# Counts summed beside the row sums in one PSUM bank, node keys and slot numbers read from PSUM

## The chip, the core and the metric

One core of one Trainium2 chip runs the whole program in one launch. The metric is the device time in microseconds (us), the median of several executions. The engines are TensorE (PE, with its weight loads shown as PEld), VectorE (DVE), ScalarE (ACT), GpSimd (POOL) and SyncE (SP). POOL issues every indirect DMA of this kernel.

## The reference

The input is x (6250 nodes x 256) and 100,000 edges (src, dst). The part that matters here is the graph convolution:

```
h = layernorm(x)
agg_in[n]  = sum over edges with dst == n of h[src]     # direction 0
agg_out[n] = sum over edges with src == n of h[dst]     # direction 1
mean[n]    = agg[n] / max(count of edges of n, 1)
```

The two means go through folded weights into a GRU gate step, which gives x + h'. After that a router picks 2 of 6 experts per node, and each expert is a three-layer network; its outputs are added into the result. The convolution's linear maps are folded into the gate weights, so the sums run over rows of h itself. A node without edges gets no bias, for which the kernel keeps a flag per node.

## The kernel before

**Stages.** The program runs in this order:

1. Rank: DVE and PE rank the edges of direction 0 by destination bucket (128 nodes make a bucket; there are 49 buckets).
2. First sort (about 125 to 472 us): 512 tiles of 128 edges of direction 0 are sorted on PE, in 32 turns of 4 groups of 4 tiles. For each tile DVE makes a row word (L995, 128 columns) and DVE or ACT makes a step column (788 float16 values: on DVE L998, on ACT L615); PE multiplies them in four 393-column matmuls (L1640). DVE makes 2 of the 4 step columns of a group. Meanwhile POOL scatters the other 272 tiles of direction 0 by indirect DMA (L402). The scattered list is read back (SP, L521), and `decode_rows(0)` on DVE (L1034 to L1048) turns both parts into gather rows.
3. Direction 0 (about 503 to 1569 us): POOL gathers the 128 table rows of each of 782 tiles by indirect DMA (L441) into a ring of 16 slots in SBUF. PE sums them bucket by bucket (`bucket_sum`, L1695). During the first 8 buckets DVE and PE also rank the edges of direction 1 (`place_keys`, L965 and L1613); during the rest PE also sorts direction 1 (5 groups of 4 tiles per bucket, `later_groups`), with DVE making one step column of four and ACT three.
4. Direction 1 (about 1569 to 2584 us): 782 gathers again (ring of 32 slots), `bucket_sum`, and behind each bucket the gate step, the router and the stores.
5. Experts (about 2644 us to the end): POOL gathers tokens and adds results (L458, L469).

**A bucket's sum.** A table row is stored as float16 high part (256 columns) and low part (256 columns, scaled by 2048). `first_onehots` and `more_onehots` on DVE make, for each batch of 4 slots, a one-hot matrix that says which of the bucket's 128 nodes each gathered row belongs to: `tensor_tensor(is_equal)` of `receiver` and `node_key`, both in SBUF, 512 columns (L1094 in direction 0, L1409 in direction 1). `node_key` is made once per bucket (L1085, L1397). For each slot PE runs one 512-column matmul into the bank `sums[k]` (L1716) and one 1-column matmul with `ones_col` into the bank `counts[k]` (L1717). A wait on `rows_landed` (through SP, L529) stands ahead of each batch, and the last matmul of a batch frees its ring slots (`slot_done`), on which POOL waits before it gathers into them again. In direction 0 two banks alternate (k = j % 2); in direction 1 only k = 0 is used. A batch that holds edges of two buckets is visited for both, so there are 244 visits of 4 slots in a direction, 976 slots for 49 buckets or about 20 per bucket, while POOL gathers each of the 782 tiles once, about 16 per bucket.

**A bucket's mean.** On `bucket_done` DVE takes the reciprocal of the count (L1114 to L1118, or L1211 to L1217). ACT scales the high half into `hi_mean` (L607). DVE adds the scaled low half (L1121 or L1221, `scalar_tensor_tensor`), which raises `evac_done`. In direction 0 ACT then stores the mean to memory (`spill_mean`, L634); DVE waits for `evac_done` before it makes further one-hots. `mean_a` waits on DVE for an earlier store of the same buffer (`spill_landed`).

**Order.** All queues are written out by hand, with semaphores between them; each engine runs its own list in order. In direction 0 DVE's list for a bucket is: first one-hot, 3 sort groups (or a part of the ranking), mean of the bucket before, remaining one-hots, 2 sort groups (or the next part of the ranking).

Of the kernel before, what the change touches and what calls it, by code (L numbers as in the profile page):

```python
# [42 lines left out]
KEY = 256  # L43
SORTED_TILES = 512
# [50 lines left out]
def gnn_moe_program(nc, x, edges, w, out, table, lists, means, routed):  # L95
    ctx = ExitStack()
    with ctx:
# [41 lines left out]
        def twin_sb(name, shape):  # L139
# [44 lines left out]
        node_key = sb("node_key", [P, 2, P], F32)  # L184

        decode_work = [carve("live", [NS], I32) for _ in range(3)]
        at["live"] = max(at["live"], LIVE + WIDE_RING * D)
        gather_row_0 = carve("live", [NS], I32)
        receiver_0 = carve("live", [NS])
        assert at["live"] - 2 * NS >= LIVE + WIDE_RING * D  # L190
# [26 lines left out]
        hi_mean = sb("hi_mean", [P, D], F32)  # L217
# [94 lines left out]
                 "node_onehot_used key_ready node_onehot_ready bucket_done inv_ready hi_mean_ready "  # L312
# [17 lines left out]
        sums, counts = (banks[4], banks[6]), (banks[5], banks[7])  # L330
# [19 lines left out]
        def _(pool):  # L350
# [81 lines left out]
            for d in range(2):  # L432
                pool.wait_ge(S["decoded"], 2 * d + 1)
                for i in range(TILES):
# [4 lines left out]
                    if i % BATCH == 0 and i >= ring_slots[d]:  # L439
                        pool.wait_ge(S["slot_done"], d * NS + i + BATCH - ring_slots[d])  # L440
                    g.indirect_dma_start(  # L441
                        out=rings[d][:, i % ring_slots[d], :], out_offset=None, in_=table[:],
# [97 lines left out]
        def _(act):  # L540
# [93 lines left out]
            def spill_mean(j, k):  # L634
                hi_mean_step(j + 1, k)
# [13 lines left out]
            def bucket_columns(r, n_, limit=None):  # L649
# [3 lines left out]
                spill_mean(r * TURN + (SORT_BUCKET + n_ - 1), (n_ + 1) % 2)  # L653
# [59 lines left out]
            def out_mean(r, o):  # L713
                hi_mean_step(r * 2 + (BUCKETS + o + 1), 0)
# [147 lines left out]
        def _(v):  # L862
# [130 lines left out]
            def sort_step(d, t, i, words, slots):  # L993
# [3 lines left out]
                if i not in (LATER_ACT_TILES if d else ACT_TILES):  # L997
                    ins = e.tensor_scalar(slots, iota_cols[:], slot_of[d][:, bass.ds(t, 1)], 2.0,  # L998
                                          ALU.is_le, ALU.mult)
                ins.then_inc(S["sort_ready"], 1)  # L1000

            def later_groups(r, first, last):
                for g in range(first, last):
                    v.wait_ge(S["sort_used"], r * (sum(BURST) * TURN) + (SORT_GROUPS + g + 1))
                    v.sem_inc(S["turn"], 1)
                    for i in range(GROUP):
                        buf = g % SETS * GROUP + i
                        sort_step(1, r * (sum(BURST) * TURN * GROUP) + (g * GROUP + i), i, row_word[:, buf, :],
                                  slot_step[:, buf, :])
# [42 lines left out]
            def decode_receivers(d):  # L1052
                s2 = decode_rooms[d][2]
                v.wait_ge(S["owners_summed"], d + 1)
# [7 lines left out]
            def first_groups(first, last):  # L1062
                with v.Fori(first, last) as r:
                    for g_ in range(SETS):
                        v.wait_ge(S["sort_used"], r * SETS + (g_ + 1))
                        v.sem_inc(S["turn"], 1)
                        for i in range(GROUP):
                            k = g_ * GROUP + i
                            sort_step(0, r * SORT_BUFS + k, i, row_word[:, k, :], slot_step[:, k, :])
# [41 lines left out]
            def bucket_mean(d, j, k, dest):  # L1111

                v.wait_ge(S["bucket_done"], j + (d * BUCKETS + 1))
                e.tensor_scalar(has_edge[:, bass.ds(j, 1)], counts[k][:, 0:1], 1.0, None, ALU.min)  # L1114
                e.tensor_scalar(inv_count[:, 0:1], counts[k][:, 0:1], 1.0, LO_SCALE, ALU.max, ALU.mult
                                ).then_inc(S["inv_step"], 1)
                v.wait_ge(S["inv_step"], j + (d * BUCKETS + 1))
                e.reciprocal(inv_count[:, 1:2], inv_count[:, 0:1]).then_inc(S["inv_ready"], 1)  # L1118
# [923 lines left out]
```

## Time and profile before

| what | us |
|---|---|
| median of 3 runs | 3040.43 (3040.27 to 3041.02) |
| profiled execution, its own time | 3047.64 |
| its span, first to last instruction | 3045.6 |
| POOL busy | 2136.2 (70%) |
| PE busy | 2501.0 (82%) |
| DVE busy | 1771.6 (58%) |
| ACT busy | 1213.4 (40%) |

The profile shows one execution. A group row names the line, the engine, the operation, output<-input, the number of instructions, their busy time and mean duration in ns, and the idle time of the engine just before them with what ended it. "issue" is time for which the profile shows no one that was waited for. A row of the timeline begins with start and duration in us.

### The profile page before, as it was taken

The page shows a single profiled execution, that of the slowest core. Times are in us where ns is not written, and L with a number is a line of the kernel's source. Part 1 is how long each engine was busy: PE and PEld are TensorE (multiplying, and loading weights), DVE is VectorE, ACT ScalarE, POOL GpSimd, SP SyncE. Part 2 cuts the span into 40 slices and gives each one's busy share as a digit, 9 for nine tenths or more (in the row PEclk, how much of TensorE's full clock was granted, in tenths as well). Part 3 has the DMA queues.
Part 4 walks back from the last instruction along what each step waited for, and adds up shares of the span by engine and source line. Part 5 has one row for each costly group of instructions (what it writes and reads, how often), then busy time and mean ns, then how long its engine had stood idle before and what let it go on. Part 6 is the DMA issues. An engine that isn't in the chain of part 4 may idle for free. (4 is left out here: it accounts for less than half of the span.)

```text
span 3045.6 us, 60812 instructions
## 1 busy us (share of the span) xinstructions
PE 2501.0 (82%) x14509; PEld 1546.6 (51%) x14510; DVE 1771.6 (58%) x5419; ACT 1213.4 (40%) x1940; POOL 2136.2 (70%) x2101
## 2 busy tenths in 40 slices
PE   5899994667899998988958887888788887599895
PEld 2355552223445454544525555555555555377774
DVE  8877775765555555555635666667576766522221
ACT  6377770005666666666601111111111211044443
POOL 0377776765777777777777777777777777267875
PEclk9999997878999999999968999999899999599998
DMA  5011101335333333333334444444444444135553
GB/s 170 10 35 38 50 18 51 100 88 158 106 107 108 105 106 101 107 107 106 109 112 122 130 130 128 123 126 126 129 129 126 128 124 120 41 62 80 79 79 52
DMA packets 176190, 298.86 MB, mean 98 GB/s; under 512 B 49731, under 2 KB 121412, under 8 KB 176070
## 3 DMA queue, kind: packets, MB, share of 16 engines
q0 software_dynamic: 104512, 234.02, 29.6%
q10 hardware_dynamic: 49718, 41.41, 4.3%
q1 hardware_dynamic: 21840, 22.20, 2.3%
q14 instruction: 89, 0.73, 0.1%
q8 instruction: 31, 0.51, 0.1%
HBM read 255.56 MB, written 41.91 MB: 98 GB/s over the span
## 5 line engine op out<-in xcount | busy, mean ns | idle before, releaser
L441 POOL DMA_INDIRECT ring<-split_rows,live x782 | 784.5, 1003 | 289.1 <-issue 233.2
L441 POOL DMA_INDIRECT over<-split_rows,gather_row x782 | 774.8, 991 | 238.5 <-issue 231.3
L1640 PE MATMUL bank<-over,over 128*128 128x393 f16 x5184 | 897.8, 333 | 15.7 <-ACT over L615 15.7
L1640 PEld LDWEIGHTS bank<-over,over 128*128 128x128 f16 x5184 | 505.3, 99 | 385.0 <-ACT over L615 16.7
L615 ACT ACTIVATE over<-live,live 128x788 f16<-128x788 f16 x588 | 504.0, 938 | 258.4 <-PE bank L1640 175.5
L402 POOL DMA_INDIRECT list<-sort,sort x272 | 283.0, 1040 | 204.7 <-DVE sort L979 114.8
L1716 PE MATMUL bank<-over,dense 128*128 x976 | 290.9, 401 | 159.2 <-SPq L529 87.4
L1716 PE MATMUL bank<-ring,dense 128*128 x976 | 288.3, 403 | 115.0 <-SPq L529 70.3
L1717 PE MATMUL bank<-ones_col,dense 128*128 128x1 f16 x1952 | 331.8, 170 | 0.0
L995 DVE TENSOR_SCALAR over<-iota_cols,live,live 128x128 f32<-128x128 f16 x784 | 233.4, 350 | 139.6 <-PE bank L1640 139.4
L607 ACT ACTIVATE hi_mean<-bank,inv_count 128x256 f32<-128x256 f32 x98 | 46.5, 475 | 580.2 <-DVE inv_count L1118 323.7
L1716 PEld LDWEIGHTS bank<-over,dense 128*128 x976 | 98.7, 101 | 322.3 <-issue 241.1
L615 ACT ACTIVATE over<-live,sort 128x788 f16<-128x788 f16 x256 | 226.3, 942 | 69.7 <-PE bank L1640 68.3
L1716 PEld LDWEIGHTS bank<-ring,dense 128*128 x976 | 99.2, 102 | 265.7 <-issue 177.1
L1964 PE MATMUL bank<-over,over 128*128 128x256 f32 x864 | 207.2, 404 | 29.6 <-issue 29.2
L469 POOL DMA_INDIRECT out<-over,dense x108 | 175.0, 1620 | 76.6 <-issue 51.4
L1780 PE MATMUL bank<-dense,dense 128*128 128x256 f32 (+1 forms) x588 | 225.2, 383 | 0.0
L1094 DVE TENSOR_TENSOR dense<-live,node_key 128x512 f32 x244 | 169.0, 693 | 93.0 <-DVE dense L1121 37.7
L995 DVE TENSOR_SCALAR over<-iota_cols,sort,sort 128x128 f32<-128x128 f16 x512 | 163.1, 342 | 83.4 <-PE bank L1640 82.5
L1781 PE MATMUL bank<-w_gate_low,dense 128*128 128x256 f32 (+1 forms) x588 | 209.9, 357 | 0.0
L1782 PE MATMUL bank<-dense,dense 128*128 128x256 f32 (+1 forms) x588 | 207.3, 353 | 0.0
L1964 PEld LDWEIGHTS bank<-over,over 128*128 128x128 f32 x864 | 175.2, 204 | 59.5 <-issue 32.8
(305 smaller groups left out, 3518.7 us busy)
## 6 DMA issues: line engine op xcount, KB each, us to landing
norm<-in_x SPq DMA_DIRECT2D x20, 640.0 KB
ring<-split_rows,live POOLq DMA_INDIRECT x782
over<-split_rows,gather_row POOLq DMA_INDIRECT x782, 2.7
split_rows<-over SPq DMA_DIRECT2D x10, 640.0 KB, 3.4
dense<-in_x ACTq DMA_DIRECT2D x50, 128.0 KB, 2.2
dense<-in_edge_means ACTq DMA_DIRECT2D x50, 128.0 KB, 2.9
out<-dense ACTq DMA_DIRECT2D x25, 256.0 KB, 2.4
routed_rows<-dense ACTq DMA_DIRECT2D x25, 256.0 KB
```

The costliest lines, as they stand in the source:

```text
L402: g.indirect_dma_start(out=lists[0][:], out_offset=bass.IndirectOffsetOnAxis(ap=list_at[:, t_:t_ + 1], axis=0), in_=payload[:, 0, t_:t_ + ...
L441: g.indirect_dma_start(out=rings[d][:, i % ring_slots[d], :], out_offset=None, in_=table[:], in_offset=bass.IndirectOffsetOnAxis(ap=gather ...
L469: g.indirect_dma_start(out=out[:], out_offset=bass.IndirectOffsetOnAxis(ap=token[:, 2 * i + h:2 * i + h + 1], axis=0), in_=result[:, i % S ...
L615: a.activation(out_, iota_half, ACT.Sign, scale=-1.0, bias=slot_of[d][:, bass.ds(t, 1)]).then_inc(S["column_ready"], 1)
L995: ins = e.tensor_scalar(words, iota_cols[:, 0:P], row_of[d][:, bass.ds(t, 1)], pay_word[d][:, bass.ds(t, 1)], ALU.is_equal, ALU.mult)
L1640: ins = t.matmul(bank[h][:, 0:HS + 1], rows_(half), slots(h), start=False, stop=False, skip_group_check=True)
L1716: summed = t.matmul(sums[k][:, :], oh, rows, start=False, stop=False, skip_group_check=True)
L1717: ins = t.matmul(counts[k][:, 0:1], oh, ones_col[:], start=False, stop=False, skip_group_check=True)
L1780: t.matmul(o, a_hi, b_hi, start=first, stop=False, skip_group_check=True)
L1781: t.matmul(o, a_hi, b_lo, start=False, stop=False, skip_group_check=True)
L1782: return t.matmul(o, a_lo, b_hi, start=False, stop=last, skip_group_check=True)
L1964: ins = t.matmul(stream_bank[k][:, m * 2 * P:(m + 1) * 2 * P], w_stage[:, k, n_, c, m * P:m * P + P], right[:, k, c, :], start=(c == 0), s ...
```

## The change

- A ring slot grows from 512 to 528 float16 columns (`SLOT`); column 512 of each slot is set to 1.0 once by DVE (two memsets), and gathers write columns 0 to 511 as before.
- For each slot PE runs a 256-column matmul (high part) and a 257-column matmul (low part and the 1.0) into the same 257 columns of one bank. So high and low add up in PSUM, and the last column is the count. The 1-column count matmul of each slot is gone; each batch ends in one 1-column matmul of zeros that carries the semaphore. The bucket's clearing is one matmul of 257 columns and not two.
- The mean is one ACT instruction, from the bank straight to `mean_a_t` or `mean_b`. DVE's `scalar_tensor_tensor`, `hi_mean` and DVE's waits on ACT are gone. The wait for `spill_landed` moves from DVE to ACT. `inv_count` has two column pairs, one for each k.
- `node_key` lies in PSUM bank 5. A copy of the slot numbers (`iota_cols`) lies in bank 7 as float16; DVE makes it once after the second turn of the first sort, behind a new wait on `fold_done`.
- DVE's step columns (L998) read the slot numbers from bank 7 in the first sort from its third turn on, and in all of the later sort.

```diff
+SLOT = 2 * D + 16
...
-        ring = sb("ring", [P, RING, 2 * D], F16)
-        rings = (ring[:], over(region_at + 4 * LIVE, [WIDE_RING, 2 * D], F16))
+        ring = sb("ring", [P, RING, SLOT], F16)
+        rings = (ring[:], over(region_at + 4 * LIVE, [WIDE_RING, SLOT], F16))
...
-        sums, counts = (banks[4], banks[6]), (banks[5], banks[7])
+        sums = (banks[4][:, 0:D + 1], banks[6][:, 0:D + 1])
+        counts = (banks[4][:, D:D + 1], banks[6][:, D:D + 1])
+        node_key = banks[5][:, 0:2 * P].rearrange("p (a m) -> p a m", a=2)
+        iota_bank = banks[7].bitcast(F16)[:, 0:STEPS]
...
-            def hi_mean_step(q, k):
+            def mean_step(q, k, dest):
                 act.wait_ge(S["inv_ready"], q)
-                a.activation(hi_mean[:], sums[k][:, 0:D], ACT.Copy, scale=inv_count[:, 1:2]
-                             ).then_inc(S["hi_mean_ready"], 1)
+                a.activation(dest, sums[k][:, 0:D], ACT.Copy, scale=inv_count[:, 2 * k + 1:2 * k + 2]
+                             ).then_inc(S["evac_done"], 1)
...
-            def spill_mean(j, k):
-                hi_mean_step(j + 1, k)
+            def spill_mean(j, k, spilled=None):
+                act.wait_ge(spill_landed[k], (j // 2 if spilled is None else spilled) * 16 + 16)
+                act.sem_inc(S["turn"], 1)
+                mean_step(j + 1, k, mean_a_t[:, k, :])
...
-                    ins = e.tensor_scalar(slots, iota_cols[:], slot_of[d][:, bass.ds(t, 1)], 2.0,
+                    ins = e.tensor_scalar(slots, iota, slot_of[d][:, bass.ds(t, 1)], 2.0,
                                           ALU.is_le, ALU.mult)
...
-            first_groups(0, FIRST_TURNS)
+            first_groups(0, FIRST_TURNS, iota_cols[:])
             row_scales()
+            v.wait_ge(S["fold_done"], 2)
+            step(e.tensor_copy(banks[7][:, 0:STEPS // 2], iota_cols[:].bitcast(F32)))
+            e.memset(ring[:, :, 2 * D:2 * D + 1], 1.0)
...
-                first_groups(FIRST_TURNS + s_ * ROW_TURNS, FIRST_TURNS + (s_ + 1) * ROW_TURNS)
+                first_groups(FIRST_TURNS + s_ * ROW_TURNS, FIRST_TURNS + (s_ + 1) * ROW_TURNS, iota_bank)
...
-                v.wait_ge(S["inv_ready"], j + (d * BUCKETS + 1))
-                v.wait_ge(S["hi_mean_ready"], j + (d * BUCKETS + 1))
-                e.scalar_tensor_tensor(out=dest, in0=sums[k][:, D:2 * D], scalar=inv_count[:, 1:2],
-                                       in1=hi_mean[:], op0=ALU.mult, op1=ALU.add).then_inc(S["evac_done"], 1)
...
-                v.wait_ge(S["evac_done"], j + 3)
-                v.sem_inc(S["turn"], 1)
...
-                t.matmul(sums[k][:, :], zeros16[:, 0:P], zeros16[:], start=True, stop=False,
-                         skip_group_check=True)
-                t.matmul(counts[k][:, 0:1], zeros16[:, 0:P], ones_col[:], start=True, stop=False,
+                t.matmul(sums[k], zeros16[:, 0:P], zeros16[:, 0:D + 1], start=True, stop=False,
                          skip_group_check=True)
...
-                        summed = t.matmul(sums[k][:, :], oh, rows, start=False, stop=False, skip_group_check=True)
-                        ins = t.matmul(counts[k][:, 0:1], oh, ones_col[:], start=False, stop=False,
-                                       skip_group_check=True)
+                        t.matmul(sums[k][:, 0:D], oh, high, start=False, stop=False, skip_group_check=True)
+                        ins = t.matmul(sums[k], oh, low, start=False, stop=False, skip_group_check=True)
                         if q == BATCH - 1 and frees:
-                            summed.then_inc(S["slot_done"], BATCH)
-                    ins.then_inc(S["node_onehot_used"], 1)
+                            ins.then_inc(S["slot_done"], BATCH)
+                    t.matmul(counts[k], zeros16[:, 0:P], ones_col[:], start=False, stop=False,
+                             skip_group_check=True).then_inc(S["node_onehot_used"], 1)
```

## Rows read from the trace of the kernel before

**Rows 1.** Windows by stage: first sort, direction 0 from its sort on, direction 1

```profile
125.00:472.00 347.00, 345.15 (x2052) 200.24 (x2050) 263.52 (x801) 264.42 (x321) 262.89 (x253) 1.00 0.12 35
724.00:1569.00 845.00, 760.24 (x4827) 411.93 (x4826) 465.95 (x1378) 517.86 (x619) 644.46 (x642) 0.96 0.37 106
1569.00:2584.00 1015.00, 818.06 (x4891) 539.10 (x4890) 660.27 (x2365) 187.47 (x382) 776.42 (x796) 0.92 0.43 126
```

**Rows 2.** POOL's groups by line, windows 140:465, 724:1569, 1569:2584 and 2569:2579

```profile
L402 POOL DMA_INDIRECT list<-sort,sort x237 | 246.5, 1040 | 79.5 <-issue 79.5
...
L441 POOL DMA_INDIRECT ring<-split_rows,live x642 | 644.5, 1004 | 217.8 <-issue 193.0 <-PE bank L1716 24.8
...
L441 POOL DMA_INDIRECT over<-split_rows,gather_row x782 | 774.8, 991 | 238.5 <-issue 231.3 <-PE bank L1716 6.7 <-DVE gather_row L1048 0.5
...
L441 POOL DMA_INDIRECT over<-split_rows,gather_row x8 | 7.6, 949 | 2.4 <-issue 2.4
```

**Rows 3.** PE's longest waits for gathered rows, windows 724:1569 and 1569:2584

```profile
PE bank L1716 <- SPq L529: 66.3, 32, 6.3
...
PE bank L1716 <- SPq L529: 90.8, 50, 5.3
```

**Rows 4.** Timeline: the end of the scatter and the start of decoding

```profile
494.45 0.96 POOL L402 DMA_INDIRECT list<-sort,sort  x1 [0.30 <-issue]
...
499.91 0.26 DVE L1034 TENSOR_SCALAR live<-bank 128x96 f32<-128x96 f32 x1 [27.22 <-DMA sort<-list]
```

**Rows 5.** Timeline: one-hots beside gathers in direction 0

```profile
1009.28 3.13 DVE L1094 TENSOR_TENSOR dense<-live,node_key 128x512 f32 x4 [1.34 <-issue]
...
1009.35 1.44 POOL L441 DMA_INDIRECT ring<-split_rows,live  x1 [0.30 <-issue]
```

**Rows 6.** Timeline: a group of the first sort on DVE, beside a scatter

```profile
458.41 0.35 DVE L995 TENSOR_SCALAR over<-iota_cols,sort,sort 128x128 f32<-128x128 f16 x1 [0.77 <-PE bank L1640]
458.67 0.42 DVE L998 TENSOR_SCALAR over<-iota_cols,sort 128x788 f16<-128x788 f16 x1
...
458.80 1.12 POOL L402 DMA_INDIRECT list<-sort,sort  x1 [0.31 <-issue]
```

**Rows 7.** Timeline: two DVE instructions in progress as a gather starts, direction 1

```profile
1655.67 0.68 DVE L1204 TENSOR_TENSOR dense<-bank,dense 128x512 fp32r<-128x512 f32 x1
...
1656.10 0.95 POOL L441 DMA_INDIRECT over<-split_rows,gather_row  x1 [0.30 <-issue]
...
1631.87 0.42 DVE L1259 SCALAR_TENSOR_TENSOR dense<-dense,dense 128x256 f32<-128x256 f32 x1 [0.17 <-DVE dense L1255]
...
1632.02 1.09 POOL L441 DMA_INDIRECT over<-split_rows,gather_row  x1 [0.30 <-issue]
```

**Rows 8.** Timeline: PE over one bucket of direction 0 without a wait

```profile
951.75 0.38 PE L1716 MATMUL bank<-ring,dense 128*128 x1
...
951.99 0.38 PE L1716 MATMUL bank<-ring,dense 128*128 x1
...
971.29 0.38 PE L1716 MATMUL bank<-ring,dense 128*128 x1
```

**Rows 9.** 256-column matmuls: timeline of two, and a group of the page

```profile
2551.63 0.28 PE L1781 MATMUL bank<-w_gate_low,dense 128*128 128x256 f32 x1
2551.75 0.28 PE L1782 MATMUL bank<-dense,dense 128*128 128x256 f32 x1
...
L1964 PE MATMUL bank<-over,over 128*128 128x256 f32 x864 | 207.2, 404 | 29.6 <-issue 29.2 <-ACT over L826 0.4
```

**Rows 10.** Timeline: a mean in the ranking part of direction 0

```profile
610.12 0.16 DVE L1118 RECIPROCAL inv_count<-inv_count 128x1 f32<-128x1 f32 x1
...
610.90 0.48 DVE L1121 SCALAR_TENSOR_TENSOR dense<-bank,inv_count,hi_mean 128x256 f32<-128x256 f32 x1 [0.62 <-ACT hi_mean L607]
```

**Rows 11.** Groups of the page: step columns of the first sort, and a PSUM read

```profile
L998 DVE TENSOR_SCALAR over<-iota_cols,sort x256: 410/421/574, 123.6 to 462.2; 128x788 f16<-128x788 f16 x128
...
L970 DVE COPY_PREDICATED sort<-over,bank 128x784 f32<-128x784 uint16 x100 | 102.3, 1023 | 30.2 <-PE bank L1621 30.0
```

More of the change, by code:

```diff
@@ L441, in _ @@
                     g.indirect_dma_start(
-                        out=rings[d][:, i % ring_slots[d], :], out_offset=None, in_=table[:],
+                        out=rings[d][:, i % ring_slots[d], 0:2 * D], out_offset=None, in_=table[:],
                         in_offset=bass.IndirectOffsetOnAxis(ap=gather_row[d][:, i:i + 1], axis=0),
@@ L1053, in decode_receivers @@
                 s2 = decode_rooms[d][2]
+                if d == 1:
+                    e.memset(rings[1][:, :, 2 * D:2 * D + 1], 1.0)
                 v.wait_ge(S["owners_summed"], d + 1)
@@ L1060, in decode_receivers, with first_groups @@
                 v.wait_ge(S["decoded"], 2 * d + 2)
-            def first_groups(first, last):
+            def first_groups(first, last, iota):
                 with v.Fori(first, last) as r:
@@ L1109, in more_onehots, with mean_a @@
                         visit(b)
[L1111 to L1115, printed above, removed]
+            def mean_a(j, k):
+                v.wait_ge(S["bucket_done"], j + 1)
+                e.tensor_scalar(has_edge[:, bass.ds(j, 1)], counts[k], 1.0, None, ALU.min)
+                e.tensor_scalar(inv_count[:, 2 * k:2 * k + 1], counts[k], 1.0, LO_SCALE, ALU.max, ALU.mult
                                 ).then_inc(S["inv_step"], 1)
-                v.wait_ge(S["inv_step"], j + (d * BUCKETS + 1))
-                e.reciprocal(inv_count[:, 1:2], inv_count[:, 0:1]).then_inc(S["inv_ready"], 1)
-                v.wait_ge(S["inv_ready"], j + (d * BUCKETS + 1))
-                v.wait_ge(S["hi_mean_ready"], j + (d * BUCKETS + 1))
-                e.scalar_tensor_tensor(out=dest, in0=sums[k][:, D:2 * D], scalar=inv_count[:, 1:2],
-                                       in1=hi_mean[:], op0=ALU.mult, op1=ALU.add).then_inc(S["evac_done"], 1)
-            def mean_a(j, k, spilled):
-                v.wait_ge(spill_landed[k], spilled * 16 + 16)
-                v.sem_inc(S["turn"], 1)
-                bucket_mean(0, j, k, mean_a_t[:, k, :])
-                v.wait_ge(S["evac_done"], j + 3)
-                v.sem_inc(S["turn"], 1)
+                v.wait_ge(S["inv_step"], j + 1)
+                e.reciprocal(inv_count[:, 2 * k + 1:2 * k + 2], inv_count[:, 2 * k:2 * k + 1]).then_inc(S["inv_ready"], 1)
             def rank_bucket(j, before, after):
@@ L1135, in rank_bucket @@
                 if j:
[L1136 removed]
+                    mean_a(j - 1, (j - 1) % 2)
                 more_onehots(begun)
@@ L1210, in out_means @@
                 v.wait_ge(S["bucket_done"], j + (BUCKETS + 1))
-                e.tensor_scalar(inv_count[:, 0:1], counts[0][:, 0:1], 1.0, LO_SCALE, ALU.max, ALU.mult
+                e.tensor_scalar(inv_count[:, 0:1], counts[0], 1.0, LO_SCALE, ALU.max, ALU.mult
                                 ).then_inc(S["inv_step"], 1)
-                e.tensor_scalar(flags[:, 0:2, 1:2], counts[0][:, 0:1].rearrange("p (a o) -> p a o", o=1).to_broadcast([P, 2, 1]),
+                e.tensor_scalar(flags[:, 0:2, 1:2], counts[0].rearrange("p (a o) -> p a o", o=1).to_broadcast([P, 2, 1]),
                                 1.0, None, ALU.min)
@@ L1714, in visit @@
                         oh = hots[:, bass.ds(buf, 1), q * P:q * P + P].rearrange("p a m -> p (a m)")
-                        rows = batches[:, bass.ds(part, 1), q * 2 * D:(q + 1) * 2 * D].rearrange("p a m -> p (a m)")
-                        summed = t.matmul(sums[k][:, :], oh, rows, start=False, stop=False, skip_group_check=True)
-                        ins = t.matmul(counts[k][:, 0:1], oh, ones_col[:], start=False, stop=False,
-                                       skip_group_check=True)
+                        high = batches[:, bass.ds(part, 1), q * SLOT:q * SLOT + D].rearrange("p a m -> p (a m)")
+                        low = batches[:, bass.ds(part, 1), q * SLOT + D:q * SLOT + 2 * D + 1].rearrange("p a m -> p (a m)")
+                        t.matmul(sums[k][:, 0:D], oh, high, start=False, stop=False, skip_group_check=True)
+                        ins = t.matmul(sums[k], oh, low, start=False, stop=False, skip_group_check=True)
                         if q == BATCH - 1 and frees:
-                            summed.then_inc(S["slot_done"], BATCH)
-                    ins.then_inc(S["node_onehot_used"], 1)
+                            ins.then_inc(S["slot_done"], BATCH)
+                    t.matmul(counts[k], zeros16[:, 0:P], ones_col[:], start=False, stop=False,
+                             skip_group_check=True).then_inc(S["node_onehot_used"], 1)
                 with pe.If(hi > lo):
@@ L1728, in bucket_sum @@
                 visit(hi, False)
-                t.matmul(counts[k][:, 0:1], zeros16[:, 0:P], ones_col[:], start=False, stop=True,
+                t.matmul(counts[k], zeros16[:, 0:P], ones_col[:], start=False, stop=True,
                          skip_group_check=True).then_inc(S["bucket_done"], 1)
```

30 lines of the change are left out of this document (12 added, 18 removed).

## The prediction

> **What bounds the kernel now.** I read the windows by stage first, to see which engine has no room in each. In the first sort PE is busy 345.15 of 347 us, and its 2052 matmuls are a steady stream, 0.168 us each, 2.69 us per group of 16 [rows 1]. In the two directions no engine is full by busy time: PE is at 760 of 845 us and at 818 of 1015, POOL at 644 and 776, but POOL's share counts only the gathers.
>
> So POOL's groups come next. In direction 0 there are 642 gathers of 1004 ns, with 217.8 us idle before them, of which 193.0 is "issue" (0.30 us ahead of each) and 24.8 a wait for PE. In direction 1 there are 782 gathers of 991 ns with 231.3 us of issue and only 6.7 of PE [rows 2]. 1.004 + 0.301 is 1.305 us per tile, 20.9 us for a bucket's 16. POOL hardly waits for anybody: it gathers at its own pace from 724 to 2584 us, while PE waits for rows 66.3 and 90.8 us [rows 3]. POOL's pace sets the end of both directions.
>
> The next question is whether that pace is fixed. At the end of direction 1, with DVE nearly idle, a gather takes 949 ns [rows 2]. The excess is 55 ns x 642 = 35.3 us in direction 0 and 42 ns x 782 = 32.8 us in direction 1. The timelines show where it comes from. A gather that starts at 1009.35, while one-hots of L1094 (two SBUF inputs) are in progress, takes 1.44 us, 0.49 too long; the first one-hot, 3.13/4 = 0.78 us, ends at 1010.06, 0.71 after the gather's start [rows 5]. A scatter that starts at 458.80 takes 1.12 us; the step column L998 ends at 459.09 [rows 6]. Undisturbed it takes 0.96 [rows 4], so the excess is 0.16 and the overlap 0.29. L1259 (two SBUF inputs) ends 0.27 after a gather's start, which costs that gather 0.14 [rows 7]. In all three the excess is the overlap less 0.13 to 0.22 us. The control is L1204, which reads one PSUM and one SBUF input: it ends 0.25 us after a gather's start at 1656.10, and that gather keeps its 0.95 [rows 7]. Reading one input from PSUM is just what the change does to L1094, L1409 and most L998.
>
> The Trainium skill, page "SBUF — State Buffer", section "Who interferes with whom", says that a VectorE instruction with two SBUF inputs contends with a GpSimd instruction that reads SBUF, and one with at most one SBUF input, outside the two-port modes, does not. By that rule the whole excess under L1094 and L1409 would go; the sum below keeps some of it, and the trace agrees with the rule in L1204's 0.95 and L1259's 1.09.
>
> **The change, part by part.** The sum is made against the profiled execution (its own time 3047.64, span 3045.6) and taken off the median, 3040.43, as that execution is 7.2 us above it without a stage of its own to account for that.
>
> *Scatter.* 237 scatters of 1040 ns [rows 2] against 0.96 give 80 ns x 237 = 19 us. The scatter ends at 495.45 and decoding starts at 499.91 after waiting 27.22 us for the list [rows 4], so it sets the start of everything behind. From the third of 32 turns the step column reads PSUM; little excess stays: 18 us, bounds 0 and 19. The 27.2 us of wait is also the cover: PE's sort could end that much later at no cost, and 18 us earlier it still leaves about 9. How long is a step column from PSUM? L998 takes 421 ns for 788 columns from SBUF. The nearest row with a PSUM input is L970, 784 columns, 1023 ns [rows 11]; L1204 does 512 columns in 0.68 [rows 7]. So it lies between 0.42 and 1.03. DVE has 0.77 us idle in each group [rows 6] with two step columns in it, so up to 0.8 us a column nothing changes. I take 0.5 to 0.65, as the output is still float16 and L970 reads a second input and a mask.
>
> The same skill, page "VectorE: DVE Perf Modes", section "The perf-mode tier table (the rule you actually need)", speaks against the change: any PSUM operand caps a tensor_scalar at twice the base rate where float16 in SBUF gets four times. By it the column would be slower than L998's 421 ns, up to twice as long; no run yet shows which.
>
> *Mean in direction 0.* Today DVE issues the reciprocal at 610.12, waits 0.62 us for ACT and ends its sum at 611.38 [rows 10]: 1.1 us of DVE's queue, behind which stand the remaining one-hots. Where DVE and PE are the chain (ranking, 503 to 724 us, 7 means) that is 7 to 8 us; I take 8, bounds 0 and 12, the upper with the one-hots no longer held by `evac_done`. Later it is cover only. The spill wait moves to ACT, where the later step columns are queued behind it; the store it waits for was issued two buckets, some 40 us, earlier. If that cover were gone, ACT's columns, then PE's sort, would be late.
>
> *Direction 0 from its sort on.* POOL's floor is 16 x (0.949 + 0.305) = 20.06 us per bucket. PE, over one bucket without a wait, goes from 951.75 to 971.29, 19.54 us [rows 8], so PE has only 0.5 us left per bucket once POOL runs free, and some buckets hold more. Of 35.3 us I take 25, bounds 10 (PE takes most back) and 35.
>
> *Direction 1.* PE has 90.8 us of waits [rows 3], DVE is busy 660 of 1015. L1254, L1255 and L1259 keep two SBUF inputs. Of 32.8 us I take 27, bounds 15 and 33.
>
> *PE per slot.* Before, two starts of L1716 lie 0.24 us apart, the count included [rows 8]. After, there are 256 and 257 columns. Two 256-column matmuls start 0.12 us apart [rows 9], so 0.24 again. The other bound is L1964, 256 columns in 207.2/864 = 0.24 us each [rows 9], 0.48 a slot; its inputs are float32, one-hot and rows are float16, so I take 0.12. One zero matmul per batch more and one clearing less per bucket are some 0.15 us each and cancel: 0.
>
> *At nothing.* The bank's copy and the two memsets run once on DVE under the PE-bound sort, or in its wait; uncovered they would be about 2 us. `fold_done` is set by ACT copies that stand ahead of its step columns. The one-hots from PSUM go at L1204's pace, 0.68 for 512 columns against 0.78 now: no more DVE time. Slots of 528 columns move the same bytes, and the DMA engines are at 0.37 to 0.43 [rows 1].
>
> Sum: 18 + 8 + 25 + 27 = 78; 3040 - 78 = 2962 us. Bounds together: 25 to 99.
>
> **Rivals.** *A, the sum:* 2962, own range 2945 to 2980. Chance 0.66.
>
> *B, PE becomes the bound behind a faster POOL.* For it: 0.5 us of room in direction 0, and any wait of PE for DVE's one-hots then counts. Against: PE waits 157 us for rows in all. Direction 0 then gives 10 and direction 1 gives 15: 18 + 8 + 10 + 15 = 51, 2989 us. Chance 0.14.
>
> *C, the step column from PSUM goes at L970's pace.* Two columns take 1.2 us more per group, less 0.77 idle: 0.43 us x 120 groups = 52 us of sort, of which the 27 of waiting hide a part: decoding starts 25 us later and not 18 earlier; the other 60 of the sum stay. Gain 35: 3005 us. It decides above 0.8 us per column. Chance 0.08.
>
> *D, the change does not free POOL,* because it is not the second SBUF input that holds the gather. Against it stands L1204, for it that all these overlaps are read from coincidence in time. What is left is the mean, 8 us: 3032. Chance 0.06.
>
> *E, slower: the split slot costs PE 0.48 us.* A bucket has 20 slot visits, so 4.8 us more. Direction 0 becomes 19.54 + 4.8 = 24.3 against 20.9: 3.5 x 41 = 142 us more. Direction 1 pays 234 less 91 of wait, 143. With 26 back: about 3300 us. It turns slower above 0.24 + 1.33/20 = 0.31 us per slot. Chance 0.04. The last 0.02 is that nothing moves.
>
> **How the numbers follow.** The range, 2938 to 3000, reaches from just past the low end of the bounds (99 gained, 2941) over B to the near side of C; it holds 0.8 (A, B and a part of C), with D, E, the nothing case and most of C outside. The measurement tells a difference from 0.2%, 6 us. A, B, C and most of D are faster: 0.92. Same 0.03, slower 0.05.
>
> **What would show it.** In the profile after, L441's successor should be near 950 to 965 ns in both directions and the scatter near 965; decoding should begin near 482 us with 8 to 10 us of wait for the list; the step column from PSUM should be 0.5 to 0.65 us and PE's first sort as long as before; a slot should still be 0.22 to 0.24 us; PE's waits for rows should shrink to about 30 and 60 us. Gathers above 1.0 us would refute the main step (D), POOL waiting for PE tens of us more would be B, a step column of 0.9 us C, and a slot near 0.48 E.

## The result, and the profile after

The changed kernel takes 3069.32 us (median of 4 runs, 3060.74 to 3082.02) against 3040.72 before: a ratio of 1.0097 with an interval of 1.0062 to 1.0133. It is 1% slower where 2962 us were forecast. The profiled execution took 3082.02 us, its span is 3080.3, at the upper end of the runs; terms are therefore read from stages, not from the total.

The half of the forecast that speaks of DVE and POOL came in, but for the mean. Windows by stage, after (they answer to [rows 1]; start and end, length, busy us of PE, PEld, DVE, ACT and POOL, granted clock, DMA share, GB/s):

```profile
125.00:465.00 340.00, 338.55 (x2015) 196.75 (x2015) 293.29 (x789) 263.20 (x318) 255.96 (x258) 1.00 0.13 34
710.00:1590.00 880.00, 784.71 (x4990) 479.11 (x4988) 477.23 (x1323) 517.23 (x618) 611.82 (x642) 0.96 0.36 102
1590.00:2603.00 1013.00, 825.12 (x4991) 599.61 (x4991) 620.30 (x2275) 184.24 (x376) 746.55 (x797) 0.92 0.43 126
```

POOL's groups, after, windows 140:465, 710:1590 and the whole trace (they answer to [rows 2]):

```profile
L404 POOL DMA_INDIRECT list<-sort,sort x247 | 244.6, 990 | 80.7 <-issue 80.7
...
L443 POOL DMA_INDIRECT ring<-split_rows,live x642 | 612.4, 954 | 285.9 <-issue 183.7 <-PE bank L1710 102.2
L443 POOL DMA_INDIRECT over<-split_rows,gather_row x782 | 744.2, 952 | 266.4 <-issue 226.9 <-PE bank L1710 39.5
```

A gather takes 954 and 952 ns and no longer 1004 and 991: the excess is all but gone. The scatter falls from 1040 to 990. But POOL now waits for PE, 102.2 and 39.5 us where it waited 24.8 and 6.7. The 642 gathers of the sort part need 880 us and not 845.

The timeline of the start of decoding, after (it answers to [rows 4]):

```profile
479.53 0.96 POOL L404 DMA_INDIRECT list<-sort,sort  x1 [0.30 <-issue]
485.03 0.26 DVE L1039 TENSOR_SCALAR live<-bank 128x96 f32<-128x96 f32 x1 [13.33 <-DMA sort<-list]
```

The step columns, after, by the view of one line (minimum, median and maximum in ns, first and last start; it answers to [rows 11]):

```profile
L1003 DVE TENSOR_SCALAR over<-bank,sort x240: 609/623/635, 143.7 to 461.2; 128x788 f16<-128x788 f16 x120
L1003 DVE TENSOR_SCALAR over<-iota_cols,sort x16: 416/419/421, 122.4 to 138.2; 128x788 f16<-128x788 f16 x16
```

The step column from PSUM costs 0.62 us, 1.5 times the 0.42 from SBUF and inside the 0.5 to 0.65 taken, and PE's first sort is as dense as before (338.55 of 340). Decoding starts 14.9 us earlier, at 485.03.

PE's waits in the two directions, after (they answer to [rows 3]):

```profile
PE bank L1709 <- issue: 67.3, 91, 1.1
PE bank L1709 <- SPq L531: 18.0, 25, 3.1
...
PE bank L1709 <- issue: 110.6, 160, 0.9
PE bank L1709 <- SPq L531: 32.7, 35, 5.1
```

PE waits for rows 18.0 and 32.7 us in place of 66.3 and 90.8. What took their room is "issue": PE idle, 0.7 us at a time, with no one named that it waited for. The same rows before, in the windows of [rows 3]:

```profile
PE bank L1716 <- issue: 17.2, 52, 0.5
...
PE bank L1716 <- issue: 67.3, 139, 0.7
```

By stage, the profiled execution after the change begins decoding 15 us earlier than the one before, needs 35 us more in direction 0's sort part and 2 us less for the gathers of direction 1 (1010.8 from first to last start, 1013.0 before), and 17 us more from the last of these to the first gather of the experts (78.5 against 61.6): PE's last slot starts 30 us behind the last gather where it was 8.

The timeline shows where PE idles. First a visit with another behind it in the same bucket, before; then the same after, with two slots from ahead of it in that bucket (starts and durations in us):

```profile
954.10 0.39 PE L1716 MATMUL bank<-ring,dense 128*128 x1 [0.28 <-issue]
954.32 0.17 PE L1717 MATMUL bank<-ones_col,dense 128*128 128x1 f16 x1
954.35 0.38 PE L1716 MATMUL bank<-ring,dense 128*128 x1
...
954.83 0.38 PE L1716 MATMUL bank<-ring,dense 128*128 x1
...
955.64 0.39 PE L1716 MATMUL bank<-ring,dense 128*128 x1 [0.43 <-issue]
```

```profile
1017.52 0.27 PE L1709 MATMUL bank<-ring,dense 128*128 x1
...
1017.74 0.27 PE L1709 MATMUL bank<-ring,dense 128*128 x1
...
1021.03 0.28 PE L1709 MATMUL bank<-ring,dense 128*128 x1 [0.75 <-issue]
1021.21 0.28 PE L1710 MATMUL bank<-ring,dense 128*128 x1
1021.36 0.28 PE L1709 MATMUL bank<-ring,dense 128*128 x1
...
1021.93 0.28 PE L1709 MATMUL bank<-ring,dense 128*128 x1
...
1023.13 0.28 PE L1709 MATMUL bank<-ring,dense 128*128 x1 [0.79 <-issue]
```

A visit of 4 slots that stands behind another one took 1.54 us and now takes 2.10 (medians in direction 1: 1.62 and 2.07). Two things grew: a slot from 0.24 us to 0.30 (three steps took 0.73 us from 954.10 to 954.83, and 0.90 from 1021.03 to 1021.93), and the gap behind the fourth. A visit issued behind a sort group, when PE's array still has work queued, is another matter: there two slots start 0.22 us apart after the change (1017.52 and 1017.74), as the forecast took it. What lies between is PE's own instruction stream. The rows of the lines of the slot's matmuls, with the stream's address computations (PEldq FUSED_REGOPS), before and after:

```profile
L1716 PEldq FUSED_REGOPS  x2440: 47/74/179, 522.8 to 2590.1; - x188
```

```profile
L1709 PEldq FUSED_REGOPS  x2440: 42/79/179, 508.8 to 2631.2; - x188
L1710 PEldq FUSED_REGOPS  x1952: 46/46/51, 509.2 to 2631.3; - x196
```

Each matmul whose operand moves with the ring slot needs its address computed ahead of it by an instruction of the same stream. Before, the count matmul used the address of the one-hot that was already there and a fixed `ones_col`, so it had none. After, the low half has an address of its own: 1952 computations more, 4 per visit.

Where they count is seen from the loop's own instructions, which stand in the same stream between two visits. The first of them (ALU_OP, on the line of the loop), in the visits shown above (view of that line, windows 954:955.5 before and 1021:1023 after):

```profile
L1724 PEldq ALU_OP  x1: 32/32/32, 954.6 to 954.6; - x1
```

```profile
L1717 PEldq ALU_OP  x1: 32/32/32, 1022.1 to 1022.1; - x1
```

It starts 0.5 us behind the visit's first matmul before, and 1.0 us behind it after. From it to the first matmul of the next visit it is 1.1 us in both. Over the visits of direction 1 that follow one another with an "issue" gap, the medians of the two parts are 0.50 and 1.08 us before, 1.03 and 1.07 after. So the loop's instructions cost what they did, but they start half a microsecond later, when the array has hardly any work left to cover them.

### The profile page after: what moved, and what is told of

Same layout as the page of the kernel before. It is cut to its first block and busy times, and to the rows that moved or that the text cites. A ratio compares the mean times of both kernels' runs of the same rounds, so it can differ in the third digit from the quotient of the medians.

```text
span 3080.3 us, 63272 instructions
## 1 busy us (share of the span) xinstructions
PE 2546.0 (83%) x14899; PEld 1699.0 (55%) x14900; DVE 1795.2 (58%) x5324; ACT 1213.0 (39%) x1940; POOL 2055.6 (67%) x2101
## 5 line engine op out<-in xcount | busy, mean ns | idle before, releaser
L443 POOL DMA_INDIRECT ring<-split_rows,live x782 | 748.8, 958 | 361.3 <-issue 222.7
L443 POOL DMA_INDIRECT over<-split_rows,gather_row x782 | 744.2, 952 | 266.4 <-issue 226.9
L1709 PE MATMUL bank<-over,dense 128*128 x976 | 299.5, 311 | 156.7 <-issue 115.6
L404 POOL DMA_INDIRECT list<-sort,sort x272 | 271.1, 997 | 201.7 <-DVE sort L984 113.6
L1709 PE MATMUL bank<-ring,dense 128*128 x976 | 275.8, 296 | 118.1 <-issue 75.0
L1710 PE MATMUL bank<-over,dense 128*128 x976 | 301.2, 312 | 0.0
L1710 PE MATMUL bank<-ring,dense 128*128 x976 | 277.8, 298 | 0.0
L1773 PE MATMUL bank<-dense,dense 128*128 128x256 f32 (+1 forms) x588 | 216.7, 369 | 0.0
L1104 DVE TENSOR_TENSOR dense<-live,bank 128x512 f32 x244 | 167.6, 688 | 80.4 <-issue 38.6
L1774 PE MATMUL bank<-w_gate_low,dense 128*128 128x256 f32 (+1 forms) x588 | 202.7, 345 | 0.0
L1775 PE MATMUL bank<-dense,dense 128*128 128x256 f32 (+1 forms) x588 | 201.5, 343 | 0.0
```

The source lines that it names most:

```text
L404: g.indirect_dma_start(out=lists[0][:], out_offset=bass.IndirectOffsetOnAxis(ap=list_at[:, t_:t_ + 1], axis=0), in_=payload[:, 0, t_:t_ + ...
L443: g.indirect_dma_start(out=rings[d][:, i % ring_slots[d], 0:2 * D], out_offset=None, in_=table[:], in_offset=bass.IndirectOffsetOnAxis(ap= ...
L1709: t.matmul(sums[k][:, 0:D], oh, high, start=False, stop=False, skip_group_check=True)
L1710: ins = t.matmul(sums[k], oh, low, start=False, stop=False, skip_group_check=True)
L1773: t.matmul(o, a_hi, b_hi, start=first, stop=False, skip_group_check=True)
L1774: t.matmul(o, a_hi, b_lo, start=False, stop=False, skip_group_check=True)
```

## The experiments

Times are medians of 4 runs (10 for e8 and e12), ratios against the kernel before on the same chip, whose median was 3039.8 to 3041.3 us there. "Theory S" is that PE's instruction stream sets the length of a visit that follows another one and so has become the bound; "rival M" that it is the array's work, two matmuls of 256 columns with a weight load each instead of one of 512.

**e1: the low half from a fixed address.**

```diff
-low = batches[:, bass.ds(part, 1), q * SLOT + D:q * SLOT + 2 * D + 1].rearrange("p a m -> p (a m)")
+low = zeros16[:, 0:D + 1]
```

> The changed kernel, with the low-half matmul reading a constant tile at a fixed address and not the ring slot (the low half and the counts are left out of the sums). It has the same matmuls, columns and weight loads, but four address computations fewer per visit on PE's instruction stream. Theory S (PE's instruction stream, not its array, sets the length of a visit that follows another one): such a visit falls from 2.10 to 1.6 or 1.7 us, POOL's waits for PE nearly vanish, and the time is 2960 to 2995 us. Rival M (two matmuls of 256 columns with a weight load each are dearer than one of 512): visits stay at 2.1 and the time at 3055 to 3080 us.

Measured: 2961.65 us (2960.29 to 2962.86), ratio 0.9743 (0.9723 to 0.9763). The matmuls and columns are those of the changed kernel; only the 1952 address computations are gone, and with them 107.7 us. The two parts of a visit are 0.49 and 1.08 us again (medians of direction 1). The clock is no part of it: the later sort groups and the gate's products kept PE busy 904 us here and 903 in the changed kernel. Gathers of direction 0's sort part, window 703:1514:

```profile
L443 POOL DMA_INDIRECT ring<-split_rows,live x640 | 612.4, 957 | 199.3 <-issue 192.5 <-PE bank L1710 6.7
```

POOL waits 6.7 us for PE there, not 102.2. Rival M is refuted.

**e2: one column at a moving address.**

```diff
-low = batches[:, bass.ds(part, 1), q * SLOT + D:q * SLOT + 2 * D + 1].rearrange("p a m -> p (a m)")
+one = batches[:, bass.ds(part, 1), q * SLOT + 2 * D:q * SLOT + 2 * D + 1].rearrange("p a m -> p (a m)")
...
-ins = t.matmul(sums[k], oh, low, start=False, stop=False, skip_group_check=True)
+ins = t.matmul(counts[k], oh, one, start=False, stop=False, skip_group_check=True)
```

> The changed kernel, with the low-half matmul cut to its last column, the 1.0 of the ring slot (the low half is left out of the sums, the counts are kept). It keeps the address computation and the weight load and drops 256 of the columns. Theory S: nothing is won, visits stay at 2.0 to 2.1 us and the time at 3045 to 3080 us. Rival M: the columns were the cost, visits fall to 1.5 or 1.6 us and the time to 2960 to 2995 us.

Measured: 3195.05 us (3192.13 to 3206.39), ratio 1.0507 (1.0484 to 1.0529). Visits are as long as in the changed kernel (median 2.08 us in direction 1 against 2.07) though 256 of each slot's 513 columns are gone. That again refutes M, and not by the lower clock alone: 132 of these visits ran at 2.4 GHz (their 256-column matmuls took 0.28 us) with a median of 2.07 us, 101 at 1.2 GHz (0.39 us) with 2.11. The time is 115 us above the upper end that S expected. The windows (direction 0's sort part; direction 1 and its end), and below them the row of the address computations:

```profile
720.00:1649.00 929.00, 808.09 (x4986) 479.75 (x4985) 476.10 (x1319) 516.36 (x617) 609.93 (x641) 0.86 0.34 97
1650.00:2804.00 1154.00, 906.17 (x5258) 687.79 (x5258) 674.37 (x2528) 192.17 (x395) 746.77 (x799) 0.75 0.38 112
```

```profile
L1710 PEldq FUSED_REGOPS  x1952: 46/46/51, 510.9 to 2752.9; - x196
```

The granted clock was 0.86 and 0.75, so more of the later sort groups and of the gate's products ran at 1.2 GHz: the first kept PE busy 611 us in place of 546, the second 419 in place of 357. These 127 us match what e2 is slower than the changed kernel (125.7). An address computation took the same 46 ns at the lower clock. By the Trainium skill, page "TensorE: Matmul & The Clock Gate", section "Wait — 56ns, not 53.3ns?", PE's sequencer runs at 1.2 GHz whatever the array does; the 46 ns of both kernels agree.

**e3: the same address computations in the kernel before.** The count's column comes from a small tile of ones at a moving address.

```diff
+ones_ring = sb("ones_ring", [P, 8, 4], F16)
...
-ins = t.matmul(counts[k][:, 0:1], oh, ones_col[:], start=False, stop=False,
+one = ones_ring[:, bass.ds(part, 1), q:q + 1].rearrange("p a m -> p (a m)")
+ins = t.matmul(counts[k][:, 0:1], oh, one, start=False, stop=False,
```

> The kernel before, with the count matmul's one column of 1.0 read from a small tile at an address that moves with the ring slot, so that PE's stream has four address computations more per visit and its array has the same work. Theory S: a visit behind another goes from 1.54 to about 2.05 us, PE becomes the bound of both directions, and the time is 3060 to 3095 us (without the changed kernel's gain in the scatter). Rival M: nothing changes, 3040 us.

Measured: 3091.30 us (3089.86 to 3093.77), ratio 1.0168 (1.0146 to 1.0190). The array's work is that of the kernel before; 1952 computations of 46 ns in PE's stream cost 51 us, and the median visit behind another one goes to 2.06 us in direction 1 from 1.62 (its two parts to 1.03 and 1.06). The changed kernel stands 22 us better, which is near its gain in the scatter (14.9).

**e4: the changed kernel with the node keys in SBUF.**

```diff
-node_key = banks[5][:, 0:2 * P].rearrange("p (a m) -> p a m", a=2)
+node_key = sb("node_key", [P, 2, P], F32)
```

> The changed kernel with node_key back in SBUF. If PE sets the pace of both directions (theory S or rival M), POOL's gathers go back to about 1.00 us and the time stays at 3055 to 3085 us, as POOL only waits less for PE. If POOL's pace still counts, the excess of some 60 us comes back on top and the time is 3100 us or more.

Measured: 3080.07 us (3069.29 to 3092.08), ratio 1.0139 (1.0098 to 1.0179). Its interval overlaps the changed kernel's, while its gathers go back to 988 and 986 ns:

```profile
L443 POOL DMA_INDIRECT ring<-split_rows,live x782 | 772.8, 988 | 336.9 <-issue 223.0 <-PE bank L1710 106.4 <-DVE live L1053 7.5
L443 POOL DMA_INDIRECT over<-split_rows,gather_row x782 | 771.2, 986 | 238.1 <-issue 232.9 <-PE bank L1710 5.2
```

So with PE as the bound, what POOL gained turned into waiting for PE: 39.5 us in direction 1 after the change, 5.2 here.

**e5: the edits of e1 and e4 together.**

```diff
-node_key = banks[5][:, 0:2 * P].rearrange("p (a m) -> p a m", a=2)
+node_key = sb("node_key", [P, 2, P], F32)
...
+low = zeros16[:, 0:D + 1]
```

> The kernel of e1_low_constant (low half from a constant tile, so low half and counts are left out of the sums) with node_key back in SBUF. With PE's instruction stream light, POOL sets the pace again, so here the port's release must show: gathers at 0.985 us and not at 0.957, about 30 ns on 1424 of them, and 3000 to 3015 us against 2962. If the release is worth nothing even then, 2962 as e1.

Measured: 3013.36 us (3006.86 to 3018.68), ratio 0.9910 (0.9894 to 0.9927). Against e1 the keys in SBUF cost 51.7 us: this is what the release of the gathers from the keys is worth when PE has room. It is not quite the quantity that the forecast put at 25 + 27, as the gathers of e5 (994 and 983 ns) are already shorter than those before (1003 and 991).

**e6: the kernel before with the first sort's step columns from PSUM alone.**

```diff
+v.wait_ge(S["fold_done"], 2)
+step(e.tensor_copy(banks[7][:, 0:STEPS // 2], iota_cols[:].bitcast(F32)))
...
-first_groups(FIRST_TURNS + s_ * ROW_TURNS, FIRST_TURNS + (s_ + 1) * ROW_TURNS)
+first_groups(FIRST_TURNS + s_ * ROW_TURNS, FIRST_TURNS + (s_ + 1) * ROW_TURNS, iota_bank)
```

> The kernel before, with only the step columns of the first sort (from its third turn) made from slot numbers in PSUM. The scatter should run as in the changed kernel (1.00 and not 1.04 us each), decoding should begin some 15 us earlier, nothing else should move: 3022 to 3028 us. If PE's first sort is held up by the slower step column (the prediction's rival C), 3040 us or more.

Measured: 3030.04 us (3024.63 to 3032.32), ratio 0.9957 (0.9941 to 0.9974), 13 us faster by the ratio and so a little short of the range expected. Decoding starts at 487.55, 12.4 us earlier than before. This part is worth its gain by itself.

**e7: another order on PE.** In direction 0 the first visit of a bucket runs ahead of the third sort group and not behind it.

```diff
+with pe.If(hi > lo):
+    visit(lo, True)
+middle()
-with pe.If(hi > lo):
-    with pe.Fori(lo, hi) as b:
+with pe.If(hi > lo + 1):
+    with pe.Fori(lo + 1, hi) as b:
         visit(b, True)
...
+cut = max(ends[0], ends[1] - 1)
-later_groups(r, ends[0], ends[1])
+later_groups(r, ends[0], cut)
...
+           middle=lambda: later_groups(r, cut, ends[1]))
```

> The changed kernel, with PE's order in direction 0 altered: the first visit of a bucket runs ahead of the third sort group and not behind it, so that one visit more per bucket is issued while the array is busy with a sort group and its address computations are hidden. The work is the same. Theory S: about 1 us less in each of 40 buckets, 3025 to 3045 us, and POOL waits less for PE. Rival M: the array's work is the same, 3055 to 3080 us.

Measured: 3013.68 us (3006.42 to 3020.48), ratio 0.9898 (0.9880 to 0.9916). It is 56 us better than the changed kernel with the same work. It won more than expected in direction 0, where POOL waits 51 us for PE in place of 131, and nothing in direction 1. Its gathers (minimum, median and maximum in ns, first and last start in us):

```profile
L443 POOL DMA_INDIRECT ring<-split_rows,live x782: 940/946/5865, 489.1 to 1518.5; - x196
L443 POOL DMA_INDIRECT over<-split_rows,gather_row x782: 940/946/1288, 1519.8 to 2543.2; - x196
```

From first to last start the gathers of direction 0 take 1029.4 us (1101.6 in the changed kernel, 1065.1 before), those of direction 1 1023.4.

**e8: the same idea in direction 1.** The gate's first 12 products run between a bucket's last two visits.

```diff
-bucket_sum(1, q * 2 + 2, ends=(lo, mid))
+bucket_sum(1, q * 2 + 2, ends=(lo, mid), between=lambda: rz_products(q, 2, 0))
...
-rz_products(r, o, 0)
+n_products(r, o, 0)
 turn_b(r, o)
-n_products(r, o, 0)
```

> e7_peel, and in direction 1 the first 12 products of the gate (rz, part 0) run between the last two visits of a bucket and not behind them. Theory S: about 1 us more off each of 46 buckets, 2985 to 3015 us. Rival M: as the changed kernel, 3055 to 3080 us; or the mean's latency, which the moved products covered, comes into the open and takes the gain back (3030 us).

Measured: 3050.59 us (3042.30 to 3055.01), ratio 1.0023 (1.0009 to 1.0036): 37 us worse than e7. The moved products had covered the way from the mean to the gate; without them PE waits for DVE's part of it, a wait that was not among e7's long ones:

```profile
PE bank L1783 <- DVE dense L1227: 63.8, 48, 1.9
```

**e9: e7 with a shorter stream per visit.**

```diff
 pe.wait_ge(S["node_onehot_ready"], at_ + (d * VISITS + 1))
 pe.wait_ge(S["rows_landed"], b + (d * BATCHES + 1))
-pe.sem_inc(S["turn"], 1)
```

> e7_peel, without the semaphore step that each visit issues on PE between its two waits and its first address computation, so that the second wait falls on that computation. The array's work is the same, PE's instruction stream is one instruction shorter per visit. Theory S: visits behind one another in direction 1 go from 2.07 to 1.90 or 1.95 us, 195 of them, 20 to 35 us in all: 2980 to 2995 us. Rival M, or a step that costs nothing: 3006 to 3020 us.

Measured: 2955.64 us (2953.88 to 2959.45), ratio 0.9729 (0.9709 to 0.9748). The visits shorten as expected, to a median of 1.91 us, but the gain of 58 us over e7 is twice what 195 visits x 0.17 us = 33 us explain. Direction 1 and its end, first e7, then e9:

```profile
1520.00:2618.00 1098.00, 883.14 (x5256) 640.50 (x5254) 670.64 (x2527) 192.15 (x395) 744.91 (x797) 0.90 0.40 118
```

```profile
1512.00:2552.00 1040.00, 841.04 (x5258) 613.87 (x5256) 676.48 (x2529) 192.37 (x395) 745.73 (x797) 0.95 0.42 124
```

The same matmuls kept PE busy 42 us less, at a granted clock of 0.95 against 0.90. A stream with shorter gaps thus came with a faster array. Which of the two comes first was not separated. The later sort groups and the gate products, whose work is the same, account for 13 us of the difference (897 us of PE in place of 910); some 12 of the 58 us are left without a measured cause. The gathers of direction 1 now take 981.8 us from first to last, against a floor of 782 x 1.254 = 980.6, an estimate from the undisturbed 0.949 and 0.305 between two gathers.

**e10: e9 with the router's matmuls between visits** of the odd buckets of direction 1 (`ranks` and `route` behind the first visit, `score` ahead of the last).

```diff
-ranks(q)
...
-route(q)
-bucket_sum(1, q * 2 + 3, ends=(mid, hi))
-score(q)
+def routed():
+    ranks(q)
+    route(q)
+bucket_sum(1, q * 2 + 3, ends=(mid, hi), middle=routed, between=lambda: score(q))
```

> e9_peel_no_step, and in the odd buckets of direction 1 the router's matmuls, whose inputs are ready early, run between the first and the second visit and before the last one and not around the sum. Theory S: up to two visits more are issued while the array is busy, 0.5 to 1.5 us in 23 buckets, 10 to 30 us less than e9. If a router matmul waits for ACT there as the moved gate products of e8 waited for DVE, nothing is won or some is lost: e9 or up to 15 us more.

Measured: 2956.78 us (2956.34 to 2961.78), ratio 0.9733 (0.9713 to 0.9754), as e9. In direction 1 POOL's floor was reached already (981.7 us here); nothing was left to win there.

**e11: the changed kernel with e9's edit alone.**

```diff
-pe.sem_inc(S["turn"], 1)
```

> The changed kernel without the semaphore step of each visit on PE, the order of its work untouched. Theory S: what e9 won over e7 in direction 1 (about 58 us, of which the shorter visits are 30 and the rest a higher granted clock) comes here too, and 0.15 us of some three visits in each of 40 buckets of direction 0, 10 to 20 us: 2985 to 3005 us. If e9's gain needed the altered order of direction 0, 3040 us or more.

Measured: 2991.47 us (2988.02 to 2993.75), ratio 0.9836 (0.9820 to 0.9853). One instruction fewer per visit turns the slower kernel into one that is 1.6% faster than the kernel before. The visits explain most of the 78 us won: the median falls by 0.17 us in 148 visits of direction 0 and by 0.18 in 195 of direction 1, 60 us, and the later sort groups and gate products keep PE busy 16 us less (887 in place of 903), at a higher granted clock (0.948 over the profiled execution, 0.927 in the changed kernel's).

**e12: the kernel before with the same edit.**

```diff
-pe.sem_inc(S["turn"], 1)
```

> The kernel before without the same semaphore step. There POOL sets the pace of both directions and PE waits 157 us for rows, so a shorter stream on PE should be worth nothing: 3030 to 3042 us. If PE's stream was already part of the bound before the change, 3015 us or less.

Measured: 3042.67 us (3037.49 to 3048.25), ratio 1.0004 (0.9994 to 1.0014): nothing (0.7 us above the range expected), although the median visit of direction 1 falls from 1.62 to 1.42 us. PE waits longer for rows (169.9 us in all, 157.7 before). Before the change the stream was not the bound.

## Why the prediction was wrong

**The gathers** (25 + 27 forecast): right in mechanism. They run at 952 to 954 ns. The trace of every gather that begins while a one-hot of direction 0's sort part is in progress shows it: 108 of them took 1.20 us on average before, 107 take 0.95 after, and with the keys back in SBUF (e5) 92 take 1.18. By the Trainium skill, page "SBUF — State Buffer", section "Who interferes with whom", a VectorE instruction with at most one SBUF input, outside the two-port modes, leaves GpSimd alone; one-hots from PSUM beside gathers of 0.95 us agree with it. The worth shows only where PE has room (e1). Rival D is refuted.

**The scatter** (18): 14.9. Some 30 ns of excess per scatter stay (990 against 960), 8 us in all. By the trace 5 of them fall on nine scatters that begin beside L899 (`low_rows`, both inputs in SBUF, 1.49 us), which the change left as it was. Rival C is refuted: 0.62 us per column, below the 0.8 from which it decides.

**The mean in direction 0** (8): nothing in the changed kernel. The ranking part takes 222.5 us from the first gather to the 141st, 221.5 before. DVE no longer waits for ACT, but it waits for PE in its place. In the bucket of [rows 10] the one-hot behind the mean waited until PE gave its buffer back, so the time that the mean took was no loss there; after the change a one-hot behind a mean waits so too. Timeline of DVE, before, then after:

```profile
612.30 2.19 DVE L1094 TENSOR_TENSOR dense<-live,node_key 128x512 f32 x3 [0.91 <-PE bank L1717]
```

```profile
598.66 0.17 DVE L1128 RECIPROCAL inv_count<-inv_count 128x1 f32<-128x1 f32 x1
599.46 0.69 DVE L1104 TENSOR_TENSOR dense<-live,bank 128x512 f32 x1 [0.63 <-PE bank L1713]
```

And DVE waits 10 us more for the matmuls of the ranking. Its waits in the ranking part, before (window 503:724), then after (488:710):

```profile
DVE sort L970 <- PE bank L1621: 22.2, 6, 4.6
DVE dense L1121 <- ACT hi_mean L607: 15.4, 8, 10.7
...
DVE over L920 <- PE bank L1599: 6.4, 4, 3.4
```

```profile
DVE sort L975 <- PE bank L1615: 27.5, 6, 4.8
...
DVE over L925 <- PE bank L1593: 11.2, 4, 4.9
```

In e1 these two waits are 22.0 and 6.8 us, and the ranking part takes 212.7. So the term came in once PE's stream was light; what of these 9 us is the mean's and what the gathers' was not separated.

**PE per slot** (0): this step failed, and it carries the miss. It priced a slot by the array alone, from two starts 0.24 us apart that were issued behind a sort group, and took the cadence of two 256-column matmuls at fixed addresses for the rest (L1781 has no address computation in the whole trace). For visits issued so, that holds (0.22). For a visit behind another one it does not: there the low half's address computations lengthen the stream, 1.54 to 2.10 us per visit. In 148 visits of direction 0 and 195 of direction 1 nothing stands between a visit and the next. The argument that 0.5 us per bucket were left on PE was thus spent three times over by three such visits per bucket, 1.7 us. e1 takes the computations out and gives 2961.65 us, 0.35 from the forecast: this term was worth 107.7 us and not 0. That e1 meets the forecast so closely is partly luck. By stage its profiled execution stands 14 us better than the one before up to decoding (18 forecast), 9 in the ranking part (8), 31 in direction 0's sort part (25) and 28 in direction 1 (27): the four terms were off by 1 to 6 us, and their errors cancel in part. (These two executions differ by 87 us, the medians by 78.)

**Rivals.** What happened is B's mechanism, PE becoming the bound behind a faster POOL, but the price came from a dearer slot, as in E, at 0.56 us per visit and by the stream and not by the columns. B alone was held to 2989, because it took PE's work as unchanged; E to 3300, because its bound was a row of float32 columns. The point from which E turned the sign was put at 0.31 us per slot, which is 1.33 us more per bucket; three visits that are 0.56 us longer make 1.7, which lies beyond it.

The rows that could have told it stood in the trace of before: PE's bucket of [rows 8], read closely, has "issue" gaps of 0.28 and 0.43 us ahead of two visits, for which the profile names no one that was waited for, and L1716 has 2440 address computations where L1717 has none.

## What to carry to other kernels

Splitting a matmul at a moving address costs not only columns but an address computation in the engine's stream. Ask for each matmul in a dynamic loop whether it has a new address and whether the array still has queued work while the stream computes it; price the loop by the start of one iteration to the start of the next, not by the cadence inside. When an engine at its own pace is released, ask what the next bound is. Here it was another engine's instruction stream, and taking a single instruction from it (e9, e11) or issuing it under a block of fixed work (e7) was worth as much as the release itself or more (56 us in e7 and 78 in e11, by one instruction per visit, against 52), and e9 is 2.7% faster than the kernel before.

## What the runs showed of the hardware

- An address computation ahead of a matmul took 46 ns by its record, and each added one lengthened a visit behind another by 0.14 us (four of them took it from 1.54 to 2.10 us). That is three times the record; what fills the rest was not measured.
- From the loop's first instruction in PE's stream to the first matmul of the next visit it took 1.06 to 1.08 us (medians of direction 1: before, after, e1, e3) whatever the visit held, and 0.87 without the semaphore step (e11). As long as the array still had work queued, it did not show.
- Less work for the array came with a slower kernel: in e2 the columns fell, the visits kept their length, and the granted clock went from 0.96 and 0.91 (changed kernel, same stages) to 0.86 and 0.75, for 127 us more in the sort groups and gate products.
- A step column of 788 float16 values took 623 ns from PSUM and 419 from SBUF. Scatters that began beside one from PSUM took 0.96 us, beside one from SBUF 1.11, and in the first sort the longer column cost PE nothing (busy 338.55 of 340 us).
